# Routed expert layers: TensorE reads the first layer's weights through a register address instead of from VectorE's copy

### What is the reference?

```python
gates = xf @ rW + rb
topk_vals, topk_idx = jax.lax.top_k(gates, TOP_K)          # TOP_K = 2 of 8
topk_probs = jax.nn.softmax(topk_vals, axis=-1)
...
h = _gelu(jnp.einsum('td,edh->eth', xf, W1) + b1[:, None, :])   # 128 -> 512
y = jnp.einsum('eth,ehd->etd', h, W2) + b2[:, None, :]          # 512 -> 128
moe = jnp.einsum('te,etd->td', w, y)
x = x + gb * (shared + moe)
```

### What was edited?

The copy into `w1_now` and its semaphore `r_first` go. TensorE loads a round's expert numbers into registers, as VectorE does, and each first-layer matmul names its weights as a slice of `w1hl` at the register's value. VectorE keeps its table load, for the biases and for the second layer's weights.

```diff
-            def take_first(t, k, e):
+            def take_bias(t, k, e):
                 n = k % UNROLL
-                if from_tile(t, k, 2):
-                    dve.wait_ge(r_up, t + (k - 1))
-                v.tensor_copy(w1_now[:, n % 2, :], w1hl[:, bass.ds(e, 1), :]).then_inc(r_first, 1)
                 if from_tile(t, k, UNROLL):
                     dve.wait_ge(r_act, t + (k + 1 - UNROLL))
                 v.tensor_copy(b1_now[:, n, :], p_("b1")[:, bass.ds(e * HC + NS * HC, HC)]).then_inc(r_bias, 1)
...
-            def first_layer(t, k):
+            def first_layer(t, k, e):
                 n = k % UNROLL
                 pe.wait_ge(r_xgT, t + (k + 1))
-                pe.wait_ge(r_first, t + (k + 1))
...
                 for ch in range(HC):
                     o = routedU[n][:, ch * P:ch * P + P]
-                    high, low = w1_now[:, n % 2, ch * P:ch * P + P], w1_now[:, n % 2, H + ch * P:H + ch * P + P]
+                    high, low = w1hl[:, bass.ds(e, 1), ch * P:ch * P + P], w1hl[:, bass.ds(e, 1), H + ch * P:H + ch * P + P]
                     mm(o, high, xgT[:, n, 0, :], start=True, stop=False)
                     mm(o, high, xgT[:, n, 1, :], start=False, stop=False)
                     last = mm(o, low, xgT[:, n, 0, :], start=False, stop=True)
...
+            def experts_from(t):
+                return load(mybir.EngineType.PE, expert_i[0:1, bass.ds(t, UNROLL + 2)], UNROLL + 2, NE - 1)
+
             turn_rows(0, 0)
             shared_back(len(JOBS) - 2)
-            tile_steps(pe, routed)
+            pe.wait_ge(tiles_done, 1)
+            pe.wait_ge(wlo_done, NE)
+            tile_steps(pe, routed, experts_from)
```

More of the change, by code:

```diff
@@ L154, in program @@
         yg = pq[:].rearrange("p s k t -> p (s k t)")[:, 0:UNROLL * D].rearrange("p (n d) -> p n d", n=UNROLL)
-        w1_now = gs[:].rearrange("p s k t -> p (s k t)").bitcast(F16).rearrange("p (n h) -> p n h", n=2)
         w2_now = gd[:].rearrange("p s k t -> p s (k t)")
@@ L198, in program @@
         s_yg = [sem(f"s_yg{n}") for n in range(UNROLL)]
-        r_turned, r_num, r_xgT, r_up, r_act, r_down, r_y, r_row, r_seen, r_first, r_bias, r_second = (
+        r_turned, r_num, r_xgT, r_up, r_act, r_down, r_y, r_row, r_seen, r_bias, r_second = (
             sem(n) for n in ("r_turned", "r_num", "r_xgT", "r_up", "r_act", "r_down", "r_y", "r_row", "r_seen",
-                             "r_first", "r_bias", "r_second"))
+                             "r_bias", "r_second"))
         fin_last = sem("fin_last")
@@ L962, in routed @@
                 if inside(t, k + 1):
-                    take_first(t, k + 1, experts[k + 2])
+                    take_bias(t, k + 1, experts[k + 2])
                     copy_turned(t, k + 1)
@@ L971, in experts_from @@
                 return load(mybir.EngineType.DVE, expert_i[0:1, bass.ds(t, UNROLL + 2)], UNROLL + 2, NE - 1)
-            take_first(0, 0, experts_from(0)[1])
+            take_bias(0, 0, experts_from(0)[1])
             copy_turned(0, 0)
@@ L1195, in second_layer, with routed @@
                 last.then_inc(r_down, 1)
-            def routed(t, k, _):
+            def routed(t, k, experts):
                 if inside(t, k + 1):
@@ L1201, in routed @@
                 if inside(t, k):
-                    first_layer(t, k)
+                    first_layer(t, k, experts[k + 1])
                 if inside(t, k - 2):
                     second_layer(t, k - 2)
+            def experts_from(t):
+                return load(mybir.EngineType.PE, expert_i[0:1, bass.ds(t, UNROLL + 2)], UNROLL + 2, NE - 1)
             turn_rows(0, 0)
             shared_back(len(JOBS) - 2)
-            tile_steps(pe, routed)
+            pe.wait_ge(tiles_done, 1)
+            pe.wait_ge(wlo_done, NE)
+            tile_steps(pe, routed, experts_from)
             pe.wait_ge(r_act, TILES)
```

### What did one profiled run look like?

The page is one execution under the profiler, slowest core; times in us unless marked ns, Lnnn a source line. Parts: engine busy times, 40 slices in busy tenths (PEclk is TensorE's granted clock), DMA queues, the critical chain, the costliest instruction groups (busy, mean ns, idle before and its releaser), DMA issues.

```text
span 219.0 us, 5102 instructions
## 1 busy us (share of the span) xinstructions
PE 168.0 (77%) x1347; PEld 122.7 (56%) x1347; DVE 146.1 (67%) x603; ACT 112.5 (51%) x297; POOL 124.4 (57%) x169
## 2 busy tenths in 40 slices
PE   0542736677589999999408999999999999998700
PEld 0211634554254555444208999999999999984300
DVE  2999999999985635994306765666666667530392
ACT  2280533567335643545102777777777777765200
POOL 3435268665568867787730266566556556664250
PEclk9999995589979999999955999999999999999965
DMA  6939990010022210123113222222222222000863
GB/s 198 348 95 290 371 366 31 24 30 24 1 63 73 73 50 27 49 64 108 61 40 69 51 70 62 60 68 60 60 72 48 63 61 60 26 26 12 279 196 96
DMA packets 22409, 20.97 MB, mean 96 GB/s; under 512 B 3039, under 2 KB 17635, under 8 KB 22395
## 3 DMA queue, kind: packets, MB, share of 16 engines
q1 hardware_dynamic: 19680, 15.81, 23.8%
q0 software_dynamic: 2272, 4.24, 5.9%
q10 hardware_dynamic: 442, 0.76, 1.0%
HBM read 13.85 MB, written 6.35 MB: 92 GB/s over the span
## 4 chain that ended last, share of the span: by engine, by line
PE 42%; POOL 21%; issue 13%; DVE 13%; DMA 7%; SPq 1%; ACT 0%; DVEq 0%; POOLq 0%
POOL expert_rows L404 12%; PE psY L1194 10%; PE psG L1194 9%; POOL gd L369 3%; DMA w_raw<-expert_results 3%; PE psU L1181 2%; PE psU L1179 2%; PE psU L1180 2%; PE psY L1091 2%; POOL rstd L375 2%; POOL rows L380 2%; DVE stats L650 1%; PE psY L1191 1%; PE psG L1191 1%; DMA fst<-in_first 1%
## 5 line engine op out<-in xcount | busy, mean ns | idle before, releaser
L457 POOL DMA_INDIRECT expert_results<-pq,to_row x39 | 39.5, 1014 | 34.3 <-DVE tags L942 13.8
L404 POOL DMA_INDIRECT expert_rows<-rows,pos x32 | 34.4, 1074 | 10.5 <-issue 8.5
L525 ACT ACTIVATE hs<-psU,par 128x512 f32<-128x512 f32 x32 | 21.8, 687 | 22.8 <-PE psU L1079 22.8
L586 ACT ACTIVATE hs<-psU,b_now 128x128 f32<-128x128 f32 x80 | 22.8, 368 | 16.4 <-PE psU L1181 16.4
L948 DVE COPY gs<-w1hl 128x1024 f16 x39 | 17.6, 450 | 9.9 <-issue 9.9
L1194 PE MATMUL psY<-gd,hs 128*128 128x128 f32 x160 | 23.2, 288 | 0.0
L1091 PE MATMUL psY<-hs,w_raw 128*128 128x512 f32 x42 | 22.0, 614 | 0.0
L1194 PE MATMUL psG<-gd,hs 128*128 128x128 f32 x152 | 22.0, 288 | 0.0
L1194 PEld LDWEIGHTS psY<-gd,hs 128*128 128x128 f32 x160 | 19.4, 191 | 1.3
L1194 PEld LDWEIGHTS psG<-gd,hs 128*128 128x128 f32 x152 | 18.4, 191 | 1.3
L940 DVE COPY xgT<-psT 128x256 f16<-128x256 f16 x20 | 5.8, 291 | 17.8 <-PE psT L1165 17.8
(11 more groups left out here) (210 smaller groups left out, 464.9 us busy)
## 6 DMA issues: line engine op xcount, KB each, us to landing
w_raw<-in_w SPq DMA_DIRECT2D x20, 256.0 KB, 6.8
xg<-expert_rows SPq DMA_DIRECT2D x39, 65.0 KB, 1.8
mtab<-modulation SPq DMA_DIRECT2D x8, 256.0 KB, 5.8
x_sb<-in_x SPq DMA_DIRECT2D x4, 256.0 KB, 5.5
rows<-rows SPq DMA_DIRECT2D x8, 128.0 KB, 2.2
w_raw<-expert_results SPq DMA_DIRECT2D x4, 256.0 KB, 4.9
w_raw<-expert_results SPq DMA_DIRECT2D x2, 512.0 KB, 5.2
expert_results<-pq,to_row POOLq DMA_INDIRECT x39, 2.2
```

The source lines that it names most:

```text
L404: g.indirect_dma_start(rows_dram, bass.IndirectOffsetOnAxis(ap=pos[:, n:n + 1], axis=0), rows[:, i, k, :], None).then_inc(s_sent, 16)
L457: g.indirect_dma_start(back_dram, bass.IndirectOffsetOnAxis(ap=to_row[:, n:n + 1], axis=0), yg[:, n, :], None, bounds_check=T * TOPK - 1, ...
L525: s.activation(hs[:, u % 4, :], sharedU[u % 2][:], ACT.Gelu, bias=p_("b1")[:, r:r + 1], scale=1.0 / WSCALE).then_inc(act_done, 1)
L586: last = s.activation(hs[:, n, ch * P:ch * P + P], routedU[n][:, ch * P:ch * P + P], ACT.Gelu, bias=b1_now[:, n, ch:ch + 1], scale=1.0 / W ...
```

### How fast was the old version?

| what | before |
|---|---|
| median of 3 runs | 221.73 us (221.45 to 223.62) |
| profiled execution, span | 219.0 us |
| its own time | not given apart from the three runs: 221.45 to 223.62 us |
| PE / DVE / ACT / POOL busy | 168.0 / 146.1 / 112.5 / 124.4 us |
| last row scattered to expert_rows, then first routed matmul | 110.4 us, 115.7 us |
| last second layer of a tile ends | 197.7 us |
| PE busy from 120 to 195 us | 75.0 of 75.0 us |
| copy of the first layer's weights (L948), x39 | 17.6 us busy, 450 ns each |
| copy of the second layer's weights (L958), x39 | 16.4 us busy, 420 ns each |

### Did it help?

Change in run time: +1.1%.

The changed kernel takes 224.66 us (median of 4, 224.23 to 225.25), beside 221.59 us before (median of 4, 221.42 to 223.62): 3.07 us more, a ratio of 1.0114 with a 95% interval of 1.0066 to 1.0162. The profiled executions span 223.4 and 219.0 us: of these 4.4 us, 0.7 lie ahead of the first routed matmul (116.4 instead of 115.7 us), 3.4 in the routed stage and 0.3 behind it. 225.5 us were forecast, between 221.0 and 240.0.

What follows compares the result with a forecast made beforehand. TensorE alone was taken to bound the stage: 0 us from removing the copy, plus 3.8 us as the middle for added sequencer work, on 221.7 us, gave 225.5 us, 80% between 221.0 and 240.0.

Steps and rivals of the forecast that it cites:

- TensorE bounds the stage: Routed stage: the chain of waits runs only through TensorE's matmuls, at 2.03 us a tile.
- VectorE's copy is worth nothing: VectorE's weight copy, 17.6 us busy in all, delays no matmul, so removing it gives 0 us.
- The price of the new sequencer work: TensorE's sequencer, each round of four tiles: addresses 2.1 us plus table load 1.3 us, 3.4 us more.
- 12 address computations a tile at 44 ns: First-layer weight loads on TensorE's sequencer: one computed address each, 0.53 us a tile, 2.1 us a round.
- 1.3 us for the load: Table load at a round's start, taken from VectorE's 1.03 us idle plus part hidden under the copy before.
- at most 23 matmuls a tile at 55 ns: TensorE's sequencer, remaining work: pairs of weight load and matmul, at most 1.27 us a tile, 5.1 us a round.
- The sum over a whole round: Looped round: sequencer work of at most 8.8 us against 8.12 us, +0.65 us a round; free if it fits.
- a middle between free and +6.4 us: Whole kernel, almost ten rounds: between no cost at half the assumed pace and +6.4 us, taken as +3.8 us.
- The prediction read it as 1.8 us: Sequencer's lead at the loop's branch: from 130.7 to the matrix work's end at about 132.5; the branch uses 0.2.
- The forecast of 225.5 us: Whole kernel's time: 221.7 us plus 3.8 us for TensorE's added sequencer work; slower by over 1% had chance 0.60.
- The other bound, 21 us if the lead were lost altogether: Address work open before each first-layer weight load, 0.53 us in 39 tiles, +21 us.

### Why was the prediction right, and which step of it missed?

The main cause of the 3.07 us: at the start of every looped round TensorE's sequencer (the part whose rows are the waits, branches and register operations, and which runs ahead of the array) executes a taken branch (0.21 us) and a table load (0.82 us or more) in one place. This uses up its lead over the array, and the first tile's weight loads, each pair of high-part matmuls and each low-part matmul with an address to compute, then reach the array at the sequencer's pace. That tile's 12 first-layer matmuls start over 0.98 instead of 0.67 us. It costs 0.35 to 0.56 us in the seven rounds behind a taken branch and 0.21 us in the first looped one, 3.2 of the 3.4 us by which the routed stage grew in the profiled executions.

**TensorE bounds the stage, and VectorE's copy is worth nothing: right.** In the kernel before, TensorE was busy in 75.0 of 75.0 us of the stage. A tile took 2.03 us before and, with the change, in all but the first tile of a round. With the copy and its wait put back on top of the change the kernel took 225.98 us, against 224.66 us without them; the intervals of the two ratios meet. The stage in that trace was 0.7 us longer, but the copies were done in time, by 0.9 us or more in the looped rounds. What grew was the sequencer's time, by about 0.1 us for the wait on the copy. The prediction did not name this wait, which the change takes off the sequencer together with the copy.

**The price of the new sequencer work: right in kind, but every term is off.** The prediction took 12 address computations a tile at 44 ns, 2.1 us a round, 1.3 us for the load, and for the rest at most 23 matmuls a tile at 55 ns, 1.27 us. The trace has 8 computations a tile and a load of 0.83 us. A computation's row lasts 46 ns, but that is not its price: where the sequencer is behind, such rows start 0.12 us apart, with one matmul or two between them, so eight take about 1.0 us a tile and 4.0 us a round, almost twice the forecast. The matmuls cost it far less than assumed. From the first tile's wait for rows to the next tile's it took 1.57 to 1.60 us in the changed kernel, and 0.86 to 0.92 us with the same load but one address a tile.

**The sum over a whole round: this step failed.** The prediction compared all the sequencer's work in a round with 8.12 us of matrix work, 8.8 us at most, called it free when it fits, and took a middle between free and +6.4 us. But the new work of a round does fit (an estimate from the changed kernel's rows: 1.35 us from the branch to the first tile's wait and four tiles of about 1.5 us, some 7.4 us in a round of 8.11), and it costs all the same. With the addresses computed in the loop from its counter, and no table load, the kernel took 222.58 us beside 222.44 us, every round 8.11 us. With the load and one address a tile it took 222.74 us beside 221.81 us, with only 0.7 us more in the looped rounds. Both together cost 3.2 us there, so the two do not add. Counting per round misses that the lead is capped. The prediction read it as 1.8 us, from the branch to the end of the round's matrix work; in the trace before, the branch starts 1.49 to 1.52 us ahead of the next transposes' first weight load each time, however idle the sequencer was until then, and in the changed kernel's steady rounds it is 1.5 us again after three tiles. What counts is how much sequencer work stands in one place. Before the change the first layer's first weight load of a round started 1.66 to 1.69 us behind the branch. In the changed kernel its address computation starts only 1.66 us (steady rounds) to 1.85 us (the first taken branch) behind it, and the weight load 0.1 us after that. From there on a group of three matmuls with two addresses takes the sequencer 0.25 us, and the array 0.17 us: four groups, about 0.3 us late. The tile's second layer, 1.25 us of matrix work with no address to compute, passes through the sequencer in 0.24 us. So it gets ahead again, and the next tile is on time.

**The forecast of 225.5 us came close by luck.** The middle was taken between nothing and +6.4 us, and neither is what happened; the 3.07 us of another mechanism happened to lie between them. The middle itself is also wrong: half of 6.4 is 3.2 us, which gives 224.9 us, and not the 3.8 us that were taken. The other bound, 21 us if the lead were lost altogether, was far off, since it is lost in one tile of four for only 0.35 us or a little more.

That the load's length acts about one for one once the lead is gone is shown by doubling it: with the load done twice the kernel took 233.78 us, and a steady round 9.39 instead of 8.46 us, 0.92 us for a second load of 0.82 us. A load that came out 0.20 us longer, with 0.08 us saved behind it, made a steady round 0.14 us longer. With the load and one address a tile, rounds behind a load of 0.82 to 0.83 us were 0.03 to 0.05 us over, and the one behind a load of 0.93 us 0.20 us. With rounds of eight tiles on TensorE only the first tile of a round was much above 2.03 us and the stage was 1.0 us shorter, but the whole kernel took 225.84 us; the part behind the stage was 2.3 us longer in its profiled execution, and why stays open.

A note on the lead: before the change the trace has 14 weight loads and 15 matmuls still to start when the branch begins. The Trainium skill, "TensorE: Matmul & The Clock Gate", in the section on the architectural detail of the array, gives TensorE's engine queue a depth of 64 and lets it pull weight loads ahead of matmuls in flight. The 29 instructions fit in that; no run here shows what sets the cap.

### What carries over to other kernels?

A sequencer that runs ahead of a busy engine hides register work, but only up to its lead, and idle time from elsewhere in the loop cannot be saved up (here it stood at 1.5 us at every branch). So price such a change where the work piles up (here the branch and the table load ahead of computed addresses), and not as a sum over the round. Moving a copy off an engine that waits anyway buys nothing; before moving it onto the one that sets the time, look for a place in that engine's stream where its sequencer is ahead (no run here tries one). And take a register operation's price from the distance between the sequencer's rows, not from the length of a row.

### What did the hardware show beyond that?

- A table load of six numbers into registers took TensorE 0.82 to 0.91 us in the loop (median 0.83) and VectorE 0.82 us (median), but one of four took SyncE only 0.30 us. The Trainium skill, "DMA: Bandwidth & Descriptors", in the table of the section on latency and other measured facts, gives a floor of about 600 ns for such a load; SyncE's rows are at half of that, and the measurement decides. TensorE's own load of four numbers, from one entry further on, took 1.03 us, longer than its load of six; ten took 1.15 us (medians).
- The loop's taken branch took TensorE 208 to 230 ns, VectorE 56 ns (median) and ScalarE, GpSimd and SyncE 45 ns. When it falls through it took TensorE 76 ns.
- One address computation has a row of 46 ns in TensorE's sequencer, but in all runs with eight a tile the next such row mostly starts 0.12 us later, and a weight load that shares the address of the one ahead starts less than 0.02 us behind it when the sequencer is late.
- Of the 12 register addresses written in a tile's first layer only 8 were computed, and with registers that never change none was left in the loop. So the count is to be taken from the trace and not from the source.
